# Where the products of u and delta are made, and when a finished sum leaves PSUM

### What is the reference?

```python
delta = jax.nn.softplus(dts + dt_projs_bias[None, :, :, None])
A = -jnp.exp(A_logs.astype(jnp.float32)).reshape(K, D, N)     # K = 4 directions, D = 96, N = 16
...
def step(h, inp):
    d, u, Bt, Ct = inp
    dA = jnp.exp(d[..., None] * A)
    h = dA * h + (d * u)[..., None] * Bt[:, :, None, :]
    y = jnp.einsum('bkdn,bkn->bkd', h, Ct)
    return (h, y)
...
_, ys = jax.lax.scan(step, h0, (d_seq, u_seq, B_seq, C_seq))   # over 1024 positions
```

### Which lines change?

The three products of `u` and `delta` of each sample are made by VectorE, each some slots behind the `delta` it needs, and no longer by GpSimd. `evacuate` is issued one unit later in ScalarE's order, so one more decay exponential of the next pass stands ahead of it. The choice of units that GpSimd weighs, 22 of 48, is as it was.

```diff
@@ -63,15 +63,13 @@
 
 
 SOFT = ("ab", "ee", "el")
-PRE_V = gn_v(1) + ["pa", "po", "r1", "rr", "cv0", "cv1"] + gn_v(2) + ["s1", "b1", "dl0", "dl1"]
+PRE_V = gn_v(1) + ["pa", "po", "r1", "rr", "cv0", "cv1"] + gn_v(2) + ["s1", "b1", "dl0", "du0", "dl1", "du1"]
 PRE_A = (["su1"] + gn_a(1) + ["xp", "er", "wl", "w0", "w1"] + gn_a(2) + ["xs0", "xs1", "xs2", "xf0", "xf1", "xs3",
          "xt0", "xt1", "xd"] + [f"{s}{j}" for j in range(2) for s in SOFT])
-PRE_G = ["du0", "du1"]
 PRE_P = ["ga1", "gb1", "r", "w0", "w1", "cv0", "cv1", "ga2", "gb2", "xf0", "xf1", "xt0", "xt1",
          "dt00", "dt01", "dt10", "dt11"]
-LATE_V = ["dl2"]
+LATE_V = ["dl2", "du2"]
 LATE_A = [f"{s}2" for s in SOFT]
-LATE_G = ["du2"]
 LATE_P = ["dt20", "dt21"]
 POST_V = ["cb0", "cb1"] + gn_v(3) + [f"m{h}{n}" for h in range(2) for n in range(4)] + ["x3"] + gn_v(4)
 POST_A = gn_a(3) + ["xw", "mz0", "mz1", "ge"] + gn_a(4) + ["x4", "c0", "c1"]
@@ the table of slots (two slots per unit), its other entries unchanged @@
-AT = {... 'pool': {'du2': 22, 'du0': 80, 'du1': 92}, 'dve': {... 'dl2': 5, 'dl0': 78, 'dl1': 90}}
+AT = {... 'dve': {... 'dl2': 5, 'dl0': 78, 'dl1': 90, 'du0': 82, 'du1': 94, 'du2': 10}}
@@ -190,10 +188,8 @@
         exp_done, dbu_done, scan_done = sem("exp_done"), sem("dbu_done"), sem("scan_done")
         dve_weighed, pool_weighed = sem("dve_weighed"), sem("pool_weighed")
         sum_done, y_out = sem("sum_done"), sem("y_out")
-        prev, prea, preg, prep = (Steps(sem(f"pre_{n}"), s) for n, s in
-                                  (("dve", PRE_V), ("act", PRE_A), ("pool", PRE_G), ("pe", PRE_P)))
-        latev, latea, lateg, latep = (Steps(sem(f"late_{n}"), s) for n, s in
-                                      (("dve", LATE_V), ("act", LATE_A), ("pool", LATE_G), ("pe", LATE_P)))
+        prev, prea, prep = (Steps(sem(f"pre_{n}"), s) for n, s in (("dve", PRE_V), ("act", PRE_A), ("pe", PRE_P)))
+        latev, latea, latep = (Steps(sem(f"late_{n}"), s) for n, s in (("dve", LATE_V), ("act", LATE_A), ("pe", LATE_P)))
         pov, poa, pop = (Steps(sem(f"post_{n}"), s) for n, s in
                          (("dve", POST_V), ("act", POST_A), ("pe", POST_P)))
 
@@ -679,7 +675,7 @@
 
             def post(b, p, s):
                 at = AT["act"]
-                if s == 2 * SUM_LAG:
+                if s == 2 * (SUM_LAG + 1):
                     evacuate(b, 5)
                 if s == at["sq3"]:
                     if not (isinstance(b, int) and b == NB - 1):
@@ -754,7 +750,7 @@
                 if has_pre:
                     pre(i + 1, 1 - p, s)
                 for n in range(5):
-                    if s == 2 * (PASS * (n + 1) + SUM_LAG):
+                    if s == 2 * (PASS * (n + 1) + SUM_LAG + 1):
                         evacuate(i, n)
 
             def last_post(name):
@@ -774,7 +770,7 @@
             def inputs(b, p, u):
                 half, j, m = place(u)
                 if half == 0 and m == 0:
-                    wait_step(pool, preg if j < 2 else lateg, b, f"du{j}")
+                    wait_step(pool, prev if j < 2 else latev, b, f"du{j}")
                 if j == 0:
                     wait_spread(pool, b_in, b, half, m)
                 lb, lu = before(b, u - STATE_RING)
@@ -791,20 +787,6 @@
                 wait_scan(pool, b, u)
                 h = state[u % STATE_RING][:, :]
                 nc.gpsimd.tensor_tensor(h, h, ct[m][:, :], ALU.mult).then_inc(pool_weighed, 1)
-
-            def times_delta(steps, vsteps, b, j):
-                wait_step(pool, vsteps, b, f"dl{j}")
-                wait(pool, u_in[j], b * 64 + 64)
-                nc.gpsimd.tensor_tensor(du[:, j, :], du[:, j, :], delta[:, j, :], ALU.mult).then_inc(steps.sem, 1)
-
-            def pre(b, p, s):
-                for j in range(2):
-                    if s == AT["pool"][f"du{j}"]:
-                        times_delta(preg, prev, b, j)
-
-            def late(b, p, s):
-                if s == AT["pool"]["du2"]:
-                    times_delta(lateg, latev, b, 2)
 
             def body(i, p, has_post, has_pre):
                 for u in range(UNITS):
@@ -816,13 +798,7 @@
                         weigh(i, p, u - WEIGH_LAG)
                     elif has_post:
                         weigh(i - 1, 1 - p, u - WEIGH_LAG + UNITS)
-                    for s in (2 * u, 2 * u + 1):
-                        late(i, p, s)
-                        if has_pre:
-                            pre(i + 1, 1 - p, s)
-
-            for s in range(SLOTS):
-                pre(0, 0, s)
+
             for u in range(INPUT_LEAD):
                 inputs(0, 0, u)
             samples_loop(pool, body)
@@ -882,6 +858,12 @@
             def sum_softplus(steps, asteps, b, j):
                 wait_step(dve, asteps, b, f"el{j}")
                 V.scalar_tensor_tensor(delta[:, j, :], mm[:, :], 0.0, delta[:, j, :], ALU.max, ALU.add).then_inc(steps.sem, 1)
+
+            def times_delta(steps, b, j):
+
+                wait_step(dve, steps, b, f"dl{j}")
+                wait(dve, u_in[j], b * 64 + 64)
+                V.tensor_tensor(du[:, j, :], du[:, j, :], delta[:, j, :], ALU.mult).then_inc(steps.sem, 1)
 
             def pre(b, p, s):
                 at = AT["dve"]
@@ -912,10 +894,14 @@
                 for j in range(2):
                     if s == at[f"dl{j}"]:
                         sum_softplus(prev, prea, b, j)
+                    if s == at[f"du{j}"]:
+                        times_delta(prev, b, j)
 
             def late(b, p, s):
                 if s == AT["dve"]["dl2"]:
                     sum_softplus(latev, latea, b, 2)
+                if s == AT["dve"]["du2"]:
+                    times_delta(latev, b, 2)
 
             def post(b, p, s):
                 at = AT["dve"]
```

More of the change, by code:

```diff
@@ L81 @@
 SLOTS = 2 * UNITS
-AT = {'sync': {'in': 46, 'x3': 56, 'x1': 49, 'u0': 65, 'bc': 74, 'u1': 78, 'u2': 81, 'dt': 71}, 'pe': {'dt20': 0, 'dt21': 1, 'ga1': 4, 'gb1': 8, 'cb0': 9, 'cb1': 11, 'r': 14, 'ga3': 20, 'w0': 19, 'gb3': 22, 'w1': 23, 'cv0': 33, 'l0': 39, 'l1': 43, 'cv1': 48, 'ga4': 49, 'gb4': 51, 'ga2': 54, 'gb2': 55, 'c0': 54, 'c1': 55, 'xf0': 61, 'xf1': 64, 'xt0': 67, 'xt1': 68, 'dt00': 71, 'dt01': 73, 'dt10': 80, 'dt11': 84}, 'act': {'sp20': 3, 'sp21': 4, 'rt1': 8, 'xp': 11, 'er': 14, 'wl': 19, 'w0': 24, 'rt3': 28, 'xw': 33, 'mz0': 34, 'w1': 28, 'mz1': 36, 'ge': 45, 'rt4': 51, 'x4': 54, 'c0': 55, 'rt2': 58, 'c1': 58, 'xs0': 60, 'xs1': 61, 'xs2': 63, 'xf0': 64, 'xf1': 65, 'xs3': 66, 'xt0': 69, 'xt1': 70, 'xd': 73, 'sp00': 79, 'sp01': 81, 'sp10': 88, 'sp11': 90, 'z2': 0, 'z0': 77, 'z1': 82, 'su1': 2, 'sq1': 4, 'sq2': 56, 'sq3': 20, 'sq4': 49}, 'pool': {'du2': 22, 'du0': 80, 'du1': 92}, 'dve': {'nm1': 8, 'cb0': 12, 'cb1': 17, 'wl': 18, 'nm3': 29, 'm0': 36, 'm1': 39, 'cv0': 40, 'x3': 46, 'cv1': 55, 'nm4': 53, 'nm2': 60, 'dl2': 5, 'dl0': 78, 'dl1': 90}}
+AT = {'sync': {'in': 46, 'x3': 56, 'x1': 49, 'u0': 65, 'bc': 74, 'u1': 78, 'u2': 81, 'dt': 71}, 'pe': {'dt20': 0, 'dt21': 1, 'ga1': 4, 'gb1': 8, 'cb0': 9, 'cb1': 11, 'r': 14, 'ga3': 20, 'w0': 19, 'gb3': 22, 'w1': 23, 'cv0': 33, 'l0': 39, 'l1': 43, 'cv1': 48, 'ga4': 49, 'gb4': 51, 'ga2': 54, 'gb2': 55, 'c0': 54, 'c1': 55, 'xf0': 61, 'xf1': 64, 'xt0': 67, 'xt1': 68, 'dt00': 71, 'dt01': 73, 'dt10': 80, 'dt11': 84}, 'act': {'sp20': 3, 'sp21': 4, 'rt1': 8, 'xp': 11, 'er': 14, 'wl': 19, 'w0': 24, 'rt3': 28, 'xw': 33, 'mz0': 34, 'w1': 28, 'mz1': 36, 'ge': 45, 'rt4': 51, 'x4': 54, 'c0': 55, 'rt2': 58, 'c1': 58, 'xs0': 60, 'xs1': 61, 'xs2': 63, 'xf0': 64, 'xf1': 65, 'xs3': 66, 'xt0': 69, 'xt1': 70, 'xd': 73, 'sp00': 79, 'sp01': 81, 'sp10': 88, 'sp11': 90, 'z2': 0, 'z0': 77, 'z1': 82, 'su1': 2, 'sq1': 4, 'sq2': 56, 'sq3': 20, 'sq4': 49}, 'dve': {'nm1': 8, 'cb0': 12, 'cb1': 17, 'wl': 18, 'nm3': 29, 'm0': 36, 'm1': 39, 'cv0': 40, 'x3': 46, 'cv1': 55, 'nm4': 53, 'nm2': 60, 'dl2': 5, 'dl0': 78, 'dl1': 90, 'du0': 82, 'du1': 94, 'du2': 10}}
 MIX_PIECES, CONV_PIECES = 3, 5
```

### Where does the old version spend its time?

One profiled execution on the slowest core, in us unless ns is written; L12 is line 12 of the kernel. 1 busy time (PEld: TensorE's weight loads), 2 busy tenths in 40 slices (PEclk: granted clock), 3 DMA queues, 4 the chain that ended last, 5 costly groups with the idle time before them and its releaser, 6 DMA issues. The chain is left out here.

```text
span 5853.7 us, 54902 instructions
## 1 busy us (share of the span) xinstructions
PE 5084.6 (87%) x11424; PEld 2072.0 (35%) x11424; DVE 5131.9 (88%) x4064; ACT 3321.3 (57%) x3938; POOL 5402.2 (92%) x2340
## 2 busy tenths in 40 slices
PE   5889988888988888898988888888888889888788
PEld 2333333333333333333333333333333333333232
DVE  4899989889998989899998899999888999988794
ACT  3566556656565556656555665655565665555340
POOL 4999999999999999999999999999999999999600
PEclk8999999999999999999999999999999999998996
DMA  4544444455354444544444454444445444454316
GB/s 111 125 121 101 122 122 127 101 122 131 94 127 119 123 107 114 136 101 120 114 123 115 106 136 108 114 117 123 121 103 129 119 102 121 122 127 101 96 39 175
DMA packets 289693, 678.66 MB, mean 116 GB/s; under 512 B 126836, under 2 KB 127380, under 8 KB 287092
## 3 DMA queue, kind: packets, MB, share of 16 engines
q1 hardware_dynamic: 285876, 666.67, 45.6%
q10 hardware_dynamic: 3520, 9.44, 0.5%
HBM read 575.66 MB, written 48.23 MB: 107 GB/s over the span
## 5 line engine op out<-in xcount | busy, mean ns | idle before, releaser
L783 POOL TENSOR_TENSOR state<-du,bt 128x1024 f32<-128x1024 f32 x1536 | 3593.5, 2369 | 28.6 <-PE ypsum L505 28.6
L505 PE MATMUL ypsum<-state,ident 128*128 128x512 f32 x6144 | 3004.8, 629 | 298.1 <-POOL state L793 206.0
L738 ACT ACTIVATE decay<-delta,aneg 128x1024 f32<-128x1024 f32 x1536 | 1694.1, 1109 | 1030.0 <-DVE state L971 793.8
L965 DVE TENSOR_TENSOR_SCAN decay<-decay,state 128x1024 f32<-128x1024 f32 x832 | 1900.0, 2284 | 172.5 <-ACT decay L738 151.4
L505 PEld LDWEIGHTS ypsum<-state,ident 128*128 128x128 f32 x6144 | 1208.3, 202 | 1866.5 <-issue 1515.6
L793 POOL TENSOR_TENSOR state<-state,ct 128x1024 f32<-128x1024 f32 x704 | 1667.6, 2369 | 1.6 <-DVE state L965 1.6
L965 DVE TENSOR_TENSOR_SCAN state<-decay,state 128x1024 f32<-128x1024 f32 x704 | 1605.7, 2281 | 70.8 <-ACT decay L738 70.6
L971 DVE TENSOR_TENSOR state<-decay,ct 128x1024 f32<-128x1024 f32 x832 | 1017.2, 1223 | 136.8 <-DMA ct<-bc_d 70.7
L390 PE MATMUL mm<-xpad,r 96*96 96x512 f32 x1152 | 529.7, 596 | 1.6 <-DVE xr L863 0.9
L500 PE MATMUL ypsum<-yn,ident 128*128 128x512 f32 x384 | 263.4, 823 | 212.3 <-ACT yn L677 209.8
L390 PE MATMUL mm<-yn,selj 128*96 128x512 f32 x768 | 341.6, 594 | 8.1 <-DMA dft<-in_dft 7.2
(11 more groups left out here) (189 smaller groups left out, 3232.2 us busy)
## 6 DMA issues: line engine op xcount, KB each, us to landing
bt<-bc_d SPq DMA_DIRECT2D x2048, 128.0 KB, 3.0
ct<-bc_d SPq DMA_DIRECT2D x2048, 128.0 KB, 4.1
du<-r SPq DMA_DIRECT2D x192, 128.0 KB, 2.3
bc_d<-r SPq DMA_DIRECT2D x64, 256.0 KB, 3.0
xin<-in_x SPq DMA_DIRECT2D x33, 384.0 KB, 3.8
du<-xrev SPq DMA_DIRECT2D x96, 128.0 KB, 2.3
du<-xwrap SPq DMA_DIRECT2D x96, 128.0 KB, 2.4
x3d<-x SPq DMA_DIRECT2D x32, 384.0 KB, 3.5
```

The lines of the kernel that those rows point to most:

```text
L505: last = nc.tensor.matmul(ypsum[:, HALF * h:HALF * (h + 1)], ident[:, :], state[u % STATE_RING][:, HALF * h:HALF * (h + 1)], start=(m == 0 ...
L738: nc.scalar.activation(decay[u % DECAY_RING][:, :], delta[:, j, :], ACT.Exp, scale=aneg[:, j, n:n + 1]).then_inc(exp_done, 1)
L783: nc.gpsimd.tensor_tensor(state[u % STATE_RING][:, :], du[:, j, :], bt[m][:, :], ALU.mult).then_inc(dbu_done, 1)
L965: V.tensor_tensor_scan(h if pool_weighs(u) else d, d, h, 0.0, ALU.mult, ALU.add).then_inc(scan_done, 1)
```

### How long did it take before?

| | |
|---|---|
| median of 3 runs | 5852.83 us (5849.86 to 5857.93) |
| the profiled execution | 5855.58 us, span 5853.7 us |
| GpSimd (POOL) busy | 5402.2 us, 92% |
| VectorE (DVE) busy | 5131.9 us, 88% |
| TensorE (PE) busy | 5084.6 us, 87% |
| ScalarE (ACT) busy | 3321.3 us, 57% |
| TensorE's mean granted clock | 0.931 of full speed |

### What happened to the run time?

Run time went up by 6.7%.

The changed kernel takes 6242.19 us (median of 4, 6241.11 to 6243.66) against 5851.49 us before (5849.86 to 5857.93): a ratio of 1.0666 (1.0647 to 1.0684), slower. The profiled execution took 6241.95 us, span 6240.2 us, and TensorE's mean granted clock fell from 0.931 to 0.907.

The account below looks back on a forecast made before the run. GpSimd was taken as the limit: 161.6 us of work plus 1 idle per sample, 162.6. The period was put at 164.5, below some 167; 5.0 us saved in each of 32 samples, 160 us, gave 5690 us, range 5640 to 5790.

Parts of the forecast that it names:

- a gain of 5.0 us per sample: Whole kernel: the period of a sample was to fall by 5.0 us in each of 32 samples, 160 us.
- The later evacuation lets ScalarE make one more decay, which helps VectorE: ScalarE's order at a pass's end: one more decay before TensorE's last sum can hold it up; no size given.
- the longer wait of the next pass's first sum: TensorE at the start of a pass: its first sum waits longer for the later evacuation; no size given.
- The rival: TensorE: some 1.2 us in each of six passes makes it the limit, eating up the 6.9 us; 5865 us, slower 0.09.
- VectorE makes a product of the same shape in 1223 ns: VectorE's three moved products per sample: priced at 1223 ns each, adding 3.7 us and reaching 157.5 us.
- GpSimd sets the pace: Steady part: GpSimd, 6.9 us lighter per sample, needs 162.6 us with idle time; VectorE is close second at 157.5.
- 9.5 at worst: VectorE's idle time per sample if it keeps most of its waits and the period is some 167 us.

### Why was the prediction wrong?

The forecast was 5690 us, a gain of 160; the change costs 391. **The main cause is the later evacuation: with it alone the kernel took 6191.8 us against 5866.4 of before in the same runs, 5.6% more. With only the products moved to VectorE it took 5944.5 us, 1.2% more.** The forecast counted the moved products as a gain of 5.0 us per sample and gave the later evacuation no term in its sum.

- *The later evacuation lets ScalarE make one more decay, which helps VectorE.* This step failed. The forecast named the longer wait of the next pass's first sum beside it, but put it at nothing. At the end of a pass TensorE's next sum needs the PSUM tile that is not yet copied out, and its other matmuls stand in a fixed order behind that sum, so it stands still. One unit later in ScalarE's order meant an exponential that first waits for VectorE, and then whatever copies share the slot; at the end of the fourth pass the evacuation began at 2221.98 us where it could have begun at 2217.72. With the change TensorE waits 27.0 us per sample for evacuations, against 9.6 before (591.8 and 226.9 us in 21.9 and 23.6 samples, between 1000 and 5000 us).
- *The rival: an exponential and its wait, 1.2 us in each of six passes, for 5865 us.* The mechanism was named and given a chance of 0.09, but mis-sized and cut short: its six waits make 7.2 us per sample, and TensorE's waits for evacuations grew by 17.4, 2.9 per pass, since the exponential itself waits for VectorE and copies of the same slot come ahead too. And it does not need TensorE to become the limit: behind the held sum stand matmuls of the other layers, for whose results ScalarE and then VectorE wait in their own fixed orders. VectorE's waits for `sm` (the small values of a norm) and `delta` rose from 3.6 to 12.5 us per sample (84.4 and 274.3 us in the same stretches), 8.9 us of growth where a sample grew by 12.9; with the evacuation alone moved, and VectorE's work as before, they grew by 9.0 us where a sample grew by 11.2. With only the fourth and sixth evacuations late these waits were 11.7 us per sample, and the kernel took 6114.8 us, 4.6% over the kernel before, where the moved products alone are 1.2% and all six 6.7% over it; with only the other four late the waits were 4.0. So the two passes whose held sum has such a matmul close behind it bring over half of the loss. The other four cannot be read from a time directly: with those late the kernel took 6178.6 us, but 18 of its 96 products then took 9.9 to 11.7 us. Less what the products took beyond 1.2 us each, the estimate is 2.4% for these four and 4.0% for the two. Nor are VectorE's waits the only way of the loss: GpSimd's waits for TensorE to add up a state, which frees a buffer, rose from 1.0 to 9.8 us per sample with the evacuation alone moved; with the products moved they were 5.9, and with those four late besides 12.6. How the loss divides between the two ways stays open.
- *"VectorE makes a product of the same shape in 1223 ns."* Mis-sized. The row the price was read from has one operand in PSUM; the moved product reads both from SBUF, as does GpSimd all the time. It took 2122 ns on average in the changed kernel, and GpSimd's next operation up to 1 us longer. With the evacuation as before, nine of the products took over 8.5 us. With one operand read from PSUM instead, in 94 of the 96, each of these took 1.2 us and the kernel 5818.7 us where it took 5944.5. The Trainium skill's page "SBUF — State Buffer", section "Who interferes with whom", has a VectorE instruction with two SBUF inputs contend with a GpSimd instruction that reads SBUF; the trace agrees: with the evacuation as before, the product took 1198 ns on average with one operand in PSUM and 2322 with both in SBUF. The same page, in "SBUF: two separate sides", lets whichever starts first hold the ports for its whole instruction; by that rule a product that began while one operation of GpSimd ran would be ahead of the next ones. Here such a product stayed open for 8.69 us while three more operations of GpSimd began and ended, so here beginning first did not decide it.
- *GpSimd sets the pace; with 161.6 us of work left per sample it stays ahead of VectorE, which reaches 157.5 and is the close second.* The work came out right: 162.2 and 157.0 us without the late evacuation and without the hold-up (one operand in PSUM). But the period was to fall from 169.5 to 164.5 us and was 169.0. The forecast left VectorE 7.0 us of idle time per sample, 9.5 at worst; it kept 12.0 of the 15.9 it had. Its waits for ScalarE's decays and for `delta` were most of that, 9.2 us per sample before and still 7.6. So about 48 us were to be had in this schedule, not 160; of the 40 us between the two profiled executions, 20 lie between GpSimd's first and last input product, the rest ahead of the first and behind the last.

### What carries over to other kernels?

In a schedule of fixed orders, ask of any delayed copy out of PSUM what stands behind the matmul that waits for it: the wait is handed on through every engine whose next item in order needs one of those results. Price a moved operation by where its operands lie, not by its shape: on VectorE beside a busy GpSimd, one operand in PSUM or both in SBUF was 1.2 against 2.1 us on average and up to 11.7. And an engine that is busy for 99% hides the next limit; read what the second engine's idle time waits for before counting it as slack.

### What did the runs show of the hardware?

The hold-up goes both ways and is uneven. Either VectorE gets in when GpSimd's operation ends, and GpSimd's next one is lengthened by 1 us (kernel after, order of time):

```profile
2062.53 4.66 POOL L779 TENSOR_TENSOR state<-du,bt 128x1024 f32<-128x1024 f32 x2
...
2065.67 2.60 DVE L866 TENSOR_TENSOR du<-du,delta 128x1024 f32<-128x1024 f32 x1
...
2067.14 3.33 POOL L789 TENSOR_TENSOR state<-state,ct 128x1024 f32<-128x1024 f32 x1
```

or it waits through a run of GpSimd's operations until GpSimd itself is out of work: behind the 8.69 us product GpSimd stood idle for 7.29 us. Which of the two happened changed from one sample to the next of one execution, and nothing in these runs shows what decides it.

A long wait of TensorE can cost more than its length. The four matmuls behind the 7.93 us wait took 3.78 us, those behind the 2.92 us wait of the kernel before 1.98. The granted clock (PEclk) of the two moments, kernel after and then kernel before:

```profile
core 0: us, PE busy (x) PEld busy (x) DVE busy (x) ACT busy (x) POOL busy (x), PEclk, DMA share, GB/s
2206.00:2214.00 8.00, 7.93 (x19) 3.22 (x18) 6.90 (x5) 7.96 (x8) 8.00 (x4) 1.00 0.34 109
2224.10:2227.60 3.50, 3.50 (x4) 1.49 (x5) 3.40 (x3) 3.18 (x3) 0.00 (x0) 0.50 0.61 157
2228.00:2231.00 3.00, 3.00 (x8) 1.17 (x7) 2.94 (x2) 1.12 (x1) 1.07 (x1) 0.95 0.00 0
```

```profile
2080.20:2082.00 1.80, 1.80 (x4) 0.86 (x5) 1.80 (x1) 1.79 (x3) 1.80 (x2) 1.00 0.43 96
```

The level is 1.00 (2.4 GHz) before the long wait, 0.50 (1.2 GHz) in the matmuls behind it, and 0.95 over the 3 us from 2228. Over whole samples this did not add up: TensorE was busy for 149.7 us of a sample before and 149.1 after (1000 to 5000 us). The time went into its waits.
